# A three-layer MLP on one core: the packed input laid out partition by partition instead of block by block

### What does this kernel compute?

```python
h1 = jax.nn.relu(jnp.dot(x, W1.T) + b1)      # x 512 x 12288, W1 256 x 12288
h2 = jax.nn.relu(jnp.dot(h1, W2.T) + b2)     # W2 32 x 256
out = jnp.dot(h2, Wout.T) + bout             # 512 x 1
```

### What was edited?

The host transposes the packed array, so that all 33 pieces of a partition follow one another; the kernel reads it through a view with group and partition exchanged. A group's 128 rows of 9216 bytes, which followed one another in memory, now start 33 x 9216 = 304,128 bytes apart. Every line of the kernel below the view is as it was.

```diff
 def bass_three_layer_mlp(nc: bass.Bass, xw, consts, out, H1, H2):
+    xw = xw.rearrange("p g c -> g p c")
     groups = xw.shape[0] - 1
...
     arrays = {
-        "xw": xw,
+        "xw": np.ascontiguousarray(xw.transpose(1, 0, 2)),
```

### What did one profiled run look like?

One profiled execution on the slowest core, in us unless ns is written; L12 is line 12 of the kernel. 1 busy time (PEld: TensorE's weight loads), 2 busy tenths in 40 slices (PEclk: granted clock), 3 DMA queues, 4 the chain that ended last, 5 costly groups with the idle time before them and its releaser, 6 DMA issues.

```text
span 100.3 us, 1570 instructions
## 1 busy us (share of the span) xinstructions
PE 94.7 (94%) x416; PEld 70.3 (70%) x416; DVE 72.6 (72%) x199; ACT 76.7 (76%) x101; POOL 0.2 (0%) x4
## 2 busy tenths in 40 slices
PE   5939999999999999999999999999999999999971
PEld 1327787777777778777777777777777787787830
DVE  1147877887777877788777777778877777778841
ACT  5148888988878887898878887889878887889720
POOL 0000000000000000000000000000000000000000
PEclk9999999999999999999999999999999999999998
DMA  2999999999999999999999999999999999994000
GB/s 31 415 430 437 430 423 415 437 423 426 415 415 437 423 426 415 415 437 423 423 419 415 437 423 423 423 412 437 419 423 423 415 437 419 423 430 194 0 0 7
DMA packets 4905, 37.81 MB, mean 377 GB/s; under 512 B 676, under 2 KB 680, under 8 KB 936
## 3 DMA queue, kind: packets, MB, share of 16 engines
q1 hardware_dynamic: 4904, 37.79, 90.5%
HBM read 37.79 MB, written 0.00 MB: 377 GB/s over the span
## 4 chain that ended last, share of the span: by engine, by line
PE 90%; DMA 5%; DVE 1%; ACT 1%; issue 0%; SPq 0%; ACTq 0%
PE h_ps L181 89%; DMA landing<-xw 5%; PE h_ps L194 1%; ACT h L305 1%; DVE x_r L237 0%; SPq L131 0%; PE y_ps L201 0%; DVE h L271 0%; DVE y L275 0%; ACTq L304 0%
## 5 line engine op out<-in xcount | busy, mean ns | idle before, releaser
L181 PE MATMUL h_ps<-x_r,w_lo 128*128 128x512 f32 x192 | 76.1, 396 | 1.6 <-DVE x_r L237 1.6
L181 PE MATMUL h_ps<-x_r,w_hi 128*128 128x512 f32 x192 | 75.4, 393 | 0.0
L237 DVE CAST x_r<-landing 128x512 fp32r<-128x512 f32 x96 | 37.9, 423 | 14.6 <-DMA landing<-xw 14.6
L181 PEld LDWEIGHTS h_ps<-x_r,w_lo 128*128 128x128 f32 x192 | 36.0, 187 | 17.0 <-DVE x_r L237 5.8
L299 ACT ACTIVATE low_copy<-landing 128x1536 bf16<-128x1536 uint16 x32 | 47.0, 1468 | 0.0
L240 DVE TENSOR_TENSOR w_lo<-landing,w_hi 128x256 fp32r<-128x256 f32 x96 | 37.8, 421 | 4.9 <-ACT w_hi L297 2.8
L181 PEld LDWEIGHTS h_ps<-x_r,w_hi 128*128 128x128 f32 x192 | 36.1, 188 | 5.5
L297 ACT ACTIVATE w_hi<-landing 128x768 fp32r<-128x768 f32 x32 | 27.1, 848 | 16.1 <-DMA landing<-xw 16.1
L299 ACT ACTIVATION_READ_ACCUMULATOR low_copy<-landing (+1 forms) x32 | 6.0, 187 | 0.0
L173 PE MATMUL h_ps<-zeros 128*128 128x512 bf16 x10 | 3.3, 493 | 0.0
L256 DVE TENSOR_TENSOR w_lo<-landing,w_hi 128x256 fp32r<-128x256 f32 x1 | 0.4, 425 | 3.5 <-ACT w_hi L309 3.5
(11 more groups left out here) (13 smaller groups left out, 2.0 us busy)
## 6 DMA issues: line engine op xcount, KB each, us to landing
landing<-xw SPq DMA_DIRECT2D x30, 1152.0 KB, 8.6
landing<-xw SPq DMA_DIRECT2D x1, 1024.0 KB, 8.4
landing<-xw SPq DMA_DIRECT2D x1, 896.0 KB, 5.1
landing<-xw SPq DMA_DIRECT2D x1, 384.0 KB, 3.4
held<-consts SPq DMA_DIRECT2D x1, 36.0 KB, 8.2
out<-y SPq DMA_DIRECT2D x1, 2.0 KB
```

The lines of the kernel that those rows point to most:

```text
L181: last = nc.tensor.matmul(h1_ps[:, m, :], of_tile(w, s, t, m), x_r[:, s, t * NB:(t + 1) * NB], start=False, stop=False, skip_group_check=True)
L237: return nc.vector.tensor_copy(x_r[:, s, t * NB:(t + 1) * NB], raw_x(s, t, 1))
```

### What were the times without the change?

| | |
|---|---|
| time, median of three (lowest to highest) | 102.12 us (101.93 to 102.24) |
| the profiled execution's own time | 102.07 us |
| its span | 100.3 us |
| mean granted TensorE clock | 0.996 |
| busy: TensorE, its weight load, VectorE, ScalarE | 94.7, 70.3, 72.6, 76.7 us |
| read from HBM | 37.79 MB, 377 GB/s over the span |
| DMA packets | 4905, of which 936 are under 8 KB |

### Did it help?

About level: a run takes 0.13% less time than it did.

| | before | after |
|---|---|---|
| median (lowest to highest), 21 executions each | 102.06 us (101.86 to 102.43) | 101.94 us (101.80 to 102.08) |
| ratio, 95% interval | | 0.9987 (0.9981 to 0.9993) |
| the profiled execution's time, its span | 102.07, 100.3 us | 101.88, 100.1 us |

The account below looks back on a forecast made before the run. It took two almost equally long streams, transfers closely pacing TensorE's matmuls, as the bound. First landing 5.14 us, matmuls 88.88 us and the tail summed to 102.1 us; the forecast was 102.2 us, range 101.2 to 103.9.

Parts of the forecast that it names:

- packets, row lengths and latency stay: Loads: same bytes, 9216-byte rows and expected packet count; only row distance changes. Load latency of 8.6 us is hidden.
- the even rate for a limit of the transfer engines: Loads: 415 to 437 GB/s in every full slice looks like the transfer engines' limit, not the memory order's.
- the sum of opening landing, TensorE's stream and tail: Whole kernel: first landing 5.14 us, TensorE's matmuls 88.88 us and the tail stay, giving 102.1 us.
- if the memory served scattered rows 2% slower: Loads: 90.8 us of transfers would grow by 1.8 us, nearly all reaching the end; chance of slower 0.33.
- the first landing of 5.14 us stays: Kernel's opening: the first load's landing keeps its 5.14 us in the new layout.
- The guess that faster landings could win 0.5 to 1.5 us from the weight load's waits: TensorE's weight loads: with 2% faster memory, 0.5 to 1.5 us of 5.8 us of waits, mostly those not behind matmuls.
- The way to the other side: Loads: scattered rows spread better over memory banks, landings outrun TensorE, time about 101.2 us; chance of faster 0.27.

### Why was the prediction right or wrong?

The main cause of the outcome: the time is set by how fast the transfers bring a group, and that pace did not depend on where the rows lie, over the three distances tried. It was 2.786 us for a group, 423 GB/s, with rows following one another, 2.786 us (2.789 in a repeat) with rows 304,128 bytes apart and 2.789 us with rows 524,288 bytes apart. It is not TensorE's pace handed down either: with a third of the matmuls left out it stayed 2.786 us in the old layout and 2.785 us in the new, and the time fell by 1 us only, at the tail. TensorE's own stream is as long, so no run shows what faster transfers would have been worth. From 10 to 90 us the 16 DMA engines were busy throughout (share 1.01) in each of these kernels. The Trainium skill (HBM Reference, section Specifications (TRN2)) says that a core streaming alone gets about 425 GB/s, bounded by its 16 DMA engines; the 423 GB/s and the share of 1.01 agree.

- The step that packets, row lengths and latency stay was right: 4905 packets of the same sizes before and after, 8.6 us from issue to landing in both.
- The prediction took the even rate for a limit of the transfer engines and not of the memory's order, so that the sum of opening landing, TensorE's stream and tail stays at 102.1 us. That was right as far as the order goes: the measured 101.94 us against 102.06 are 0.12% apart. That the engines are full the share of 1.01 shows; whether what holds a full engine to this rate lies in it or behind it, no run shows. Two sizes were read a little off: the lowest full slice of the page before moved 412 GB/s and not 415, and the 102.1 us rest on three executions, where 21 gave 102.06.
- The point, 102.2 us, was set a little over that sum because scattered rows might be slower, and the time came out 0.12 us lower instead (ratio 0.9987, 0.9981 to 0.9993). The step that failed is the allowance for "if the memory served scattered rows 2% slower": 2% would be 0.056 us a group, and the pace between landings stayed between 2.785 and 2.789 us in eight traces of old and new layouts. Nothing of that risk showed at these distances; without it the point would have stayed on the sum.
- A second step failed too: that the first landing of 5.14 us stays took one trace's value for a constant. In the new layout it was 4.94 us, and this is the whole difference of the two profiled spans. But it scatters: with contiguous opening loads VectorE's first cast began at 6.38, 6.07, 6.12 and 5.92 us in four traces, with rows 304,128 bytes apart at 6.18, 6.14, 6.13, 6.18 and 6.38 us in five. Contiguous openings gave the earliest, 5.92, and also 6.38 us, as late as any. In a kernel that issues each load only when the group before has been taken, 31 loads that start alone differed by 0.35 us in all between the layouts (251.28 and 250.93 us), on overlapping executions. So the layout was not shown to make the opening faster, and where the 0.12 us come from, and whether they are the layout's, stays open; a repeat of the change gave 101.85 against 101.93 us, ratio 0.9997 (0.9987 to 1.0007). A fall of 0.12 us instead of a rise is smaller than what these runs can explain.
- The guess that faster landings could win 0.5 to 1.5 us from the weight load's waits was not tested as it stands, for no landing came faster. But those waits fell from 5.8 to 3.6 us, and TensorE's stream went from 88.88 to 88.90 us: these 2.2 us at least lay beside running matmuls and were not there to be won.
- The way to the other side, rows spreading better over the memory's banks so that the landings outrun TensorE, did not happen: the pace of the landings did not quicken, with TensorE thinned or not.

### What carries over to other kernels?

When long rows (9,216 bytes here) stream at an even rate near the most that the traces show, and the change alters neither their number nor their length, the order of the rows in memory can be free to choose, as it was here up to 524,288 bytes between rows: take the layout that the host or the next kernel likes, and measure it. To judge such a change, divide the time between the first and a late landing by the groups between them; that figure lay between 2.785 and 2.789 us in eight traces, while the opening scattered by 0.46 us from trace to trace, more than the whole effect. Thin the other stream that runs at the same length before concluding that a pace belongs to the transfers.

### What was not expected of the hardware?

Rows 524,288 bytes apart cost nothing measurable: 2.789 us a group, ratio 1.0008 (0.9985 to 1.0030). The Trainium skill (DMA: Bandwidth & Descriptors, section Latency and other measured facts) lists large power-of-two row pitches as slow for copies between HBM tensors, with 207 GB/s at this pitch where 214 is the full rate, which is 3%; loads of 9,216-byte rows into the core's memory did not show it here.

A load of 1152 KB that starts alone took 5.0 us to land; with three in flight a load took 8.6 us, but one completed every 2.79 us.
